# A six-stage network kernel: wide readings and a chunked ending in the time mixing, experts begun before their gates, masks of the attention moved ahead of the second batch row's split

**Trace summary.** One profiled execution on the slowest core, in us unless ns is written; L12 is line 12 of the kernel. 1 busy time (PEld: TensorE's weight loads), 2 busy tenths in 40 slices (PEclk: granted clock), 3 DMA queues, 4 the chain that ended last, 5 costly groups with the idle time before them and its releaser, 6 DMA issues.

```text
span 2097.1 us, 34056 instructions
## 1 busy us (share of the span) xinstructions
PE 1785.3 (85%) x11839; PEld 986.9 (47%) x11839; DVE 1339.2 (64%) x2433; ACT 921.6 (44%) x1571; POOL 402.8 (19%) x210
## 2 busy tenths in 40 slices
PE   3699899996976429998999799997779999979998
PEld 2122222233444301222222467775268888857776
DVE  4698889934565849998996321115589999831112
ACT  4047777783300312777777534342212222234443
POOL 3100000000033120000000000000099999700000
PEclk8579999998976756999999889998899999979999
DMA  5200101000000022110010000000021111000000
GB/s 168 100 23 34 43 34 41 25 12 13 0 0 0 4 91 80 40 37 34 34 43 12 31 11 20 10 20 0 3 101 61 60 43 61 1 21 20 20 20 20
DMA packets 45789, 72.93 MB, mean 35 GB/s; under 512 B 6958, under 2 KB 21320, under 8 KB 45640
## 3 DMA queue, kind: packets, MB, share of 16 engines
q1 hardware_dynamic: 44760, 70.44, 10.1%
q10 hardware_dynamic: 880, 0.56, 0.1%
HBM read 46.29 MB, written 16.26 MB: 30 GB/s over the span
## 4 chain that ended last, share of the span: by engine, by line
PE 44%; DVE 29%; POOL 11%; issue 9%; ACT 3%; DMA 2%; DVEq 0%; ACTq 0%; POOLq 0%; PEldq 0%
DVE attn_mx L546 19%; PE ps L1302 11%; POOL ssm_inj L1430 11%; PE ps L1294 11%; PE ps L688 5%; PE ps L661 4%; PE ps L1090 2%; PE ps L676 2%; ACT attn_prob L434 1%; DVE ssm_hst L1515 1%; PE ps L114 1%; DVE rwkv_state L980 1%; PE ps L1035 1%; DMA attn_KX<-attn_MR 1%; PE ps L716 1%
## 5 line engine op out<-in xcount | busy, mean ns | idle before, releaser
L546 DVE TENSOR_REDUCE attn_mx<-ps 128x1 f32<-128x512 f32 x1056 | 639.4, 683 | 73.8 <-PE ps L661 73.8
L434 ACT ACTIVATE attn_prob<-ps 128x686 f32<-128x686 f32 x768 | 527.0, 742 | 252.2 <-PE ps L676 251.9
L661 PE MATMUL ps<-attn_KX,attn_QX 64*128 64x512 bf16 x1024 | 372.8, 425 | 53.3 <-DMA attn_KX<-attn_MR 36.4
L1430 POOL TENSOR_TENSOR ssm_inj<-ssm_X,ssm_Br 128x1024 f32<-128x1024 f32 x128 | 300.4, 2387 | 67.5 <-DMA ssm_Br<-ssm_BD 67.5
L1264 DVE SCALAR_TENSOR_TENSOR x<-ps,moe_gate_e,x 128x128 f32<-128x128 f32 x256 | 72.1, 344 | 374.6 <-PE ps L1302 374.6
L1515 DVE TENSOR_TENSOR_SCAN ssm_hst<-ps,ssm_inj 128x1024 f32<-128x1024 f32 x128 | 293.2, 2291 | 22.3 <-POOL ssm_inj L1430 15.1
L688 PE MATMUL ps<-attn_prob,attn_VX 128*32 128x343 f32 x3072 | 305.6, 470 | 1.0 <-ACT attn_prob L434 1.0
L676 PE MATMUL ps<-attn_QX,attn_KX 64*128 64x343 bf16 x1536 | 263.2, 317 | 19.7 <-ACT attn_prob L434 11.2
L1209 ACT ACTIVATE moe_hid<-ps,moe_b 128x512 f32<-128x512 f32 x256 | 175.9, 687 | 235.9 <-PE ps L1294 235.9
L661 PEld LDWEIGHTS ps<-attn_KX,attn_QX 64*128 64x128 bf16 x1024 | 93.9, 94 | 384.3 <-DVE attn_mx L546 326.5
L1591 PEld LDWEIGHTS ps<-ssm_w_z,ssm_hst 128*128 128x128 f32 x2048 | 237.4, 193 | 60.7 <-DVE ssm_hst L1515 33.2
(11 more groups left out here) (296 smaller groups left out, 1183.6 us busy)
## 6 DMA issues: line engine op xcount, KB each, us to landing
ssm_Br<-ssm_BD SPq DMA_DIRECT2D x32, 512.0 KB, 4.7
attn_A<-attn_ast SPq DMA_DIRECT2D x16, 514.5 KB, 3.8
moe_W<-L_ffn_w SPq DMA_DIRECT2D x32, 256.0 KB, 3.0
attn_QX<-attn_QS SPq DMA_DIRECT2D x32, 255.8 KB
attn_KX<-attn_KS SPq DMA_DIRECT2D x32, 248.0 KB
attn_QS<-attn_qp SPq DMA_DIRECT2D x24, 264.0 KB, 4.0
attn_KS<-attn_kp SPq DMA_DIRECT2D x24, 256.0 KB, 3.5
x<-L_attn_x SPq DMA_DIRECT2D x4, 256.0 KB, 5.0
```

The lines of the kernel that those rows point to most:

```text
L434: nc.scalar.activation(prob[n % PR][:, :, :], ps[:, 2 * (n % 2):2 * (n % 2) + 2, 0:QC], ACT.Exp)\
L546: nc.vector.reduce_max(mx[:, half, col:col + 1], score[k % 3], AX_X).then_inc(score_free, 1)
L661: last = nc.tensor.matmul(score[k % 3], QX[slot][side(head), head, tile * P:(tile + 1) * P], KX[slot][side(head), head // 2, half * BANK:( ...
L1430: nc.gpsimd.tensor_tensor(inj[i % DT][:], X[:, d, cols], Br[n % RB][:, cols], ALU.mult).then_inc(inj_ready, 1)
```

**Old kernel.**

| | before |
|---|---|
| time, median of 3 runs (lowest to highest) | 2097.97 us (2094.54 to 2099.62) |
| the profiled execution: time, span | 2098.79 us, 2097.1 us |
| TensorE busy, share of the span | 1785.3 us, 85% |
| VectorE | 1339.2 us, 64% |
| ScalarE | 921.6 us, 44% |
| GpSimd | 402.8 us, 19% |
| mean granted TensorE clock | 0.898 of full speed |
| chain that ended last, by engine | PE 44%, DVE 29%, POOL 11%, issue 9%, ACT 3%, DMA 2% |

**Task.**

```python
# attention (twice): tokens are sorted by similarity to a global query
sim = (qg_n[None, None] * q_n).sum(-1).mean(-1)
sim = (sim - sim.min()) / (sim.max() - sim.min())
pos = sim > 0.9            # min and max over both batch rows
x_pos = masked_attn(pos); x_neg = masked_attn(~pos)
...
# time mixing: 16 heads of 8; k, v, r, g, w are projections of mixed tokens
def step(S, inp):
    r_t, k_t, v_t, wd_t = inp
    kv = k_t[:, :, :, None] * v_t[:, :, None, :]
    y = jnp.einsum('bhk,bhkj->bhj', r_t, S + u[None, :, :, None] * kv)
    S = S * wd_t[:, :, :, None] + kv
    return (S, y)
yn = (yg - mu) / jnp.sqrt(var + EPS)         # per head
out = (yn * ln_gamma + ln_beta) * g @ W_o
...
# experts (twice): 8 experts, the best 2 per token
logits = xf @ router_w + router_b
top_w, sel = jax.lax.top_k(logits, 2); gates = softmax(top_w)
acc = acc + (gelu(xf @ w1[i] + b1[i]) @ w2[i] + b2[i]) * gate_i
```

**Patch.** In the attention the second row's q and k are split after the masks have been computed and sent, the reduction over the partitions follows the first row's split, and the first row's remainder of q is taken before the similarity is computed. In the time mixing the value weights of all lanes are spread ahead by GpSimd, v is projected before g, the product with k is written in place in PSUM and scanned from there, one batch row at a time; the readings use a stationary 128x128 matrix and 512 moving columns, and accumulate all lanes into four banks. The ending works on four chunks of 512 columns, with the mean taken off by a matmul and the squares on ScalarE. GpSimd also forms r times k, g's mixed input and the bonus term. In the experts the router products are interleaved with the transposes, the first Gelus stand ahead of the exponential for the gates, and ScalarE's loop over the experts is unrolled with biases read in place.

The diff, cut to its core; longer runs of removed lines are left out and can be read in the kernel above.

```diff
             g.wait_ge(high_k, b + 1)
             nc.gpsimd.tensor_tensor(kf[:, b, :], kf[:, b, :], kpart[0][:, b, :], ALU.subtract).then_inc(rest_k, 1)
-            if b == 1:
+            g.wait_ge(mid_k, b + 1)
+            nc.gpsimd.tensor_tensor(kpart[2][:, b, :], kf[:, b, :], kpart[1][:, b, :], ALU.subtract).then_inc(low_k, 1)
+            if b == 0:
                 g.wait_ge(mm_ready, 1)
                 nc.gpsimd.partition_all_reduce(mm2a[:], mm2[:], P, env.rmax).then_inc(mm_all, 1)
...
+        def high_of_q(b):
+            a.wait_ge(padded, b + 2)
+            nc.scalar.activation(qpart[0][:, b, :], qf[:, b, :], ACT.Copy).then_inc(high_q, 1)
...
             if half and is_k:
                 a.wait_ge(proj_out, j + 1)
                 nc.scalar.activation(kpart[0][:, b, :], kf[:, b, :], ACT.Copy).then_inc(high_k, 1)
-                a.wait_ge(padded, b + 2)
-                nc.scalar.activation(qpart[0][:, b, :], qf[:, b, :], ACT.Copy).then_inc(high_q, 1)
                 if b == 0:
                     a.wait_ge(n2_ready, 1)
                     nc.scalar.activation(root[:], n2[:], ACT.Sqrt).then_inc(rn_ready, 1)
+                if b == 0:
+                    high_of_q(0)
+                    split_k(0)
                     split_q(0)
-                    split_k(0)
-        split_q(1)
-        split_k(1)
         a.wait_ge(masks_t, 1)
         nc.scalar.activation(mrow[:, :], bank[0][0:4 * NT, 0:P], ACT.Copy).then_inc(mrow_ready, 1)
         a.wait_ge(mrow_ready, 1)
...
             a.wait_ge(consts_out, 48)
         mask_rows(a, 0, 0)
         mask_rows(a, 1, 1)
+        split_k(1)
+        high_of_q(1)
+        split_q(1)
...
         pad(0)
+        rest_of(0)
...
-        rest_of(0)
-        pad(1)
         low_of(0)
...
+        pad(1)
         rest_of(1)
         low_of(1)
...
+        for j in range(D):
+            nc.gpsimd.tensor_copy(to_lane[:, j, :].rearrange("p (h k) -> p h k", k=D)[:, :, j:j + 1], same_head[:, :, j:j + 1])\
+                .then_inc(hs_ready, 1)
...
+            nc.gpsimd.tensor_tensor(rk[:, b, :], r_cm[:, b, :], k_cm[:, b, :], ALU.mult).then_inc(rk_ready, 1)
+        g.wait_ge(g_half, 1)
+        nc.gpsimd.tensor_tensor(mixed[0][:], mixed[0][:], xn[:], ALU.add).then_inc(mix_ready, 1)
+
+        for j in range(D):
+            for b in range(B):
+                if j >= 2:
+                    g.wait_ge(y_mm, B * (j - 2) + b + 1)
+                g.wait_ge(st_ready, B * j + b + 1)
+                nc.gpsimd.tensor_tensor(read[j % 2][:, b, :], state[j % 2][:, b, 0:T], r_cm[:, b, :], ALU.mult)\
+                    .then_inc(read_ready, 1)
+            if j == 2:
+                for c in range(NCH):
+                    g.wait_ge(bonus_out, c + 1)
+                    nc.gpsimd.tensor_tensor(part(bonus, c), part(bonus, c), part(v_cm, c), ALU.mult).then_inc(bonus_ready, 1)
...
+            if m == "g":
+                v.sem_inc(g_half, 1)
+            else:
+                nc.vector.tensor_tensor(dst[:], dst[:], xn[:], ALU.add).then_inc(mix_ready, 1)
         for i in range(2):
             ch(nc.vector.memset(state[i][:, :, 0:1], 0.0))
-        v.sem_inc(v_read, NCH)
-        v.sem_inc(y_mm, 2)
-        v.sem_inc(read_ready, 2)
         v.wait_ge(decay_step, 1)
...
+        v.wait_ge(proj_out, 2 * NCH)
+        for j in range(D):
+            for b in range(B):
+                values = ps[:, 4 + 2 * b:6 + 2 * b, :].rearrange("p k n -> p (k n)")
+                v.wait_ge(v_mm, B * j + b + 1)
+                nc.vector.tensor_tensor(values, values, k_cm[:, b, :], ALU.mult).then_inc(kv_ready, 1)
+                v.wait_ge(kv_ready, B * j + b + 1)
+                if j >= 2:
+                    v.wait_ge(read_ready, B * (j - 2) + b + 1)
+                nc.vector.tensor_tensor_scan(state[j % 2][:, b, 1:T + 1], wd_cm[:, b, :], values, 0.0, ALU.mult, ALU.add)\
+                    .then_inc(st_ready, 1)
...
+        def total(c):
+            v.wait_ge(bonus_ready, c + 1)
+            v.wait_ge(y_mm, B * (D - 1) + c // 2 + 1)
+            nc.vector.tensor_tensor(part(y, c), bank[c], part(bonus, c), ALU.add).then_inc(y_sum, 1)
+
+        def variance(c):
+            cols_c = slice(c * HPC, (c + 1) * HPC)
+            v.wait_ge(sq_ready, c + 1)
+            nc.vector.reduce_sum(stat[:, 0, cols_c], per_head(part(sq, c)), AX_X).then_inc(var_step, 1)
+            v.wait_ge(var_step, c + 1)
+            nc.vector.tensor_scalar(stat[:, 1, cols_c], stat[:, 0, cols_c], 1.0 / D, GN_EPS, ALU.mult, ALU.add).then_inc(var_ready, 1)
+
+        def normal(c):
+            v.wait_ge(root_ready, c + 1)
+            at = lambda k: stat[:, k, c * HPC:(c + 1) * HPC]
+            inverse_root(nc, ch, at(2), at(3), at(1), at(0))
+            nc.vector.tensor_tensor(per_head(part(yn, c)), per_head(bank[4 + c]),
+                                    stat[:, 2, c * HPC:(c + 1) * HPC].unsqueeze(2).broadcast_to([P, HPC, D]), ALU.mult)\
+                .then_inc(yn_ready, 1)
+
+        def gate(c):
             v.wait_ge(yn_cm, c + 1)
...
+            v.wait_ge(proj_out, 5 * NCH)
+            nc.vector.tensor_tensor(part(yg, c), part(y, c), part(g_cm, c), ALU.mult).then_inc(gated, 1)
+
+        def add(c):
+            v.wait_ge(out_mm, c + 1)
+            nc.vector.tensor_tensor(x[:, 4 * c:4 * c + 4, :], bank[4 + c].rearrange("p (t c) -> p t c", c=C), x[:, 4 * c:4 * c + 4, :],
+                                    ALU.add).then_inc(x_done, 1)
+
+        for t in range(NCH + 4):
+            for lag, stage in ((4, add), (3, gate), (2, normal), (1, variance), (0, total)):
+                if 0 <= t - lag < NCH:
+                    stage(t - lag)
...
+        def values(j, b):
+
+            if j:
+                t_.wait_ge(st_ready, B * (j - 1) + b + 1)
+            for c in (2 * b, 2 * b + 1):
+                last = nc.tensor.matmul(bank[4 + c], wv_rep[:, j, :], part(xv, c), start=True, stop=True)
+            last.then_inc(v_mm, 1)
+
+        def readings(j, b):
+
+            t_.wait_ge(read_ready, B * j + b + 1)
+            if j == 0:
+                t_.wait_ge(bonus_out, 2 * b + 2)
+            for c in (2 * b, 2 * b + 1):
+                last = nc.tensor.matmul(bank[c], to_lane[:, j, :], part(read[j % 2], c), start=(j == 0), stop=(j == D - 1))
+            last.then_inc(y_mm, 1)
...
+            if m == "v":
+                t_.wait_ge(hs_ready, D + 2)
+                values(0, 0)
+        t_.wait_ge(proj_out, 5 * NCH)
+        values(0, 1)
+        t_.wait_ge(scale_u, 1)
         t_.wait_ge(mix_read, FN * NCH)
...
+        for c in range(NCH):
+            t_.wait_ge(rk_ready, c // 2 + 1)
+            nc.tensor.matmul(bank[c], same_head_u[:], part(rk, c), start=True, stop=True).then_inc(bonus_mm, 1)
+        for j in range(D):
+            for b in range(B):
+                if j + 1 < D:
+                    values(j + 1, b)
+                readings(j, b)
...
-        a.wait_ge(gap_ready, 1)
-        nc.scalar.activation(ratio[:], gap[:], ACT.Exp).then_inc(ratio_ready, 1)
         a.sem_inc(gelu_done, FB)
...
+        a.wait_ge(b1_all_ready, 1)
+        for n in range(NE * NCH):
+            e, c = n // NCH, n % NCH
+            a.wait_ge(out_ready, n + 1)
+            for f in range(FB):
+                a.wait_ge(up_ready, n * FB + (f + 1))
+                nc.scalar.activation(hid[c % 2][:, f, :], bank[f], ACT.Gelu, bias=b1_all[:, e, f:f + 1]).then_inc(gelu_done, 1)
+            if n == 0:
+                a.wait_ge(gap_ready, 1)
+                nc.scalar.activation(ratio[:], gap[:], ACT.Exp).then_inc(ratio_ready, 1)
...
+        def route(k):
+            t_.wait_ge(ln.ready, k + 1)
+            for t in range(4 * k, 4 * k + 4):
+                last = nc.tensor.matmul(bank[6][:, t * NE:(t + 1) * NE], xn[:, t * P:(t + 1) * P], env.w["router"][:],
+                                        start=True, stop=True)
+            last.then_inc(logits_mm, 1)
+
+        for k in range(NCH):
+            ln.pe_chunk(t_, k)
+            if k:
+                route(k - 1)
+        route(NCH - 1)
```

More of the change, by code:

```diff
@@ L106, in pool, with pe_chunk @@
                 .then_inc(rstd_ready, 1)
+    def pe_chunk(t_, k):
+        if k >= 2:
+            t_.wait_ge(xn_ready, k - 1)
+        for j in range(4):
+            t_.wait_ge(xn_tm_ready, 4 * k + j + 1)
+            last = nc.tensor.transpose(banks[k % 2][:, j * P:(j + 1) * P], xn_tm[:, 4 * k + j, :], ident[:])
+        last.then_inc(transposed, 1)
     def pe(t_):
         for k in range(NCH):
[L110 to L115, removed]
+            pe_chunk(t_, k)
     def act(s):
@@ L123, in layer_norm @@
     ln.xn_tm = xn_tm
+    ln.pe_chunk = pe_chunk
     return ln
@@ L834, in rwkv @@
     xv = sb(f"{tag}_xv", [P, B, T], F32)
-    head_sum = sb(f"{tag}_head_sum", [P, H], F32)
-    wv_rep = [sb(f"{tag}_wv_rep{i}", [P, C], F32) for i in range(2)]
-    bonus = sb(f"{tag}_bonus", [P, NT, H], F32)
+    same_head = sb(f"{tag}_same_head", [P, H, D], F32)
```

(156 more changed lines are left out.)

109 lines of the change are left out of this document (28 added, 81 removed).

**Estimate beforehand.** The prediction saw the change acting in five stretches where waits between engines set the end. Time mixing 48 us, attention 16 us and experts 6 us made 70 us off: 2028 us, between 2006 and 2052 us.

**Outcome.** Run time went down by 3.1%.

The changed kernel takes 2029.99 us (median of 4 runs, 2024.93 to 2031.86) against 2096.26 us of the kernel before in the same comparison: ratio 0.9687, 95% interval 0.9674 to 0.970. The forecast was 2028 us. In the profiled execution (span 2023.2 us) TensorE is busy for 1763.2 us (87%), VectorE for 1327.1 us (66%), ScalarE for 922.8 us and GpSimd for 423.4 us, at a mean granted clock of 0.921 in place of 0.898.

What follows compares the result with a forecast made beforehand.

Steps and rivals of the forecast that it cites:

- the largest term: Time mixing: lane loop, matmuls ahead of it and ending together were to make the stage about 48 us shorter.
- two terms: Time mixing, to fall by about 48 us, and the two attention openings, to fall by 8 us each.
- its way to a slower kernel: GpSimd's reads slow scans, wide readings run at half clock: lane 14 us, attention gain hidden, near 2105 us; slower: chance 0.03.
- The pace that it forecast for VectorE: Time mixing lanes: with batch rows alternating, VectorE sets the pace, about 7.6 us a lane, 61 us in all.
- the window that it named: Time mixing: the lane loop of the kernel before, taken as 94 us with VectorE busy for 59 us.
- The stalls: Time mixing: the second row's first values and the bonus were to give back about 10 us.
- The ending was put at 29 us: Time mixing after the last scan: cut into chunks, TensorE and ScalarE working beside it, 29 us against 45 us.
- 8 us were counted for each opening: Both attention openings: masks leave earlier but first heads' loads end late, so 8 us off, twice.
- the masks' 10 us: Attention openings: mask rows were to leave some 10 us earlier.
- 3 us were forecast for each stage: Both expert stages: starting the first products before the gates gives about 3 us each, 6 us together.
- the first addition: Expert stages: gates were to bound the first addition once first products start earlier, leaving about 3 us gain.

**Why the prediction was right, and where a term was off.**

The prediction was 2028 us and the time is 2029.99 us. Its direction, its size and the order of its terms were right; the reason that it gave for the largest term was only part of the reason, and two terms were mis-sized in opposite directions. That it came within 2 us is therefore partly luck: it took 70 us off, and the two medians lie 66.3 us apart.

**The main cause.** The time mixing shrank from 213.0 to 159.2 us. With the old time mixing put back and all else as changed, the kernel took 2084.86 us, so 55 of the 66 us are its own. Its three parts gave 16.2 us ahead of the lanes, 21.9 us in the lanes and 15.7 us in the ending.

**The lanes: what was foretold, and what was missing.** The prediction held that scan, reading and values took turns, and that alternating batch rows would leave VectorE to set the pace. That is part of it. With both rows of a lane made to wait for each other the loop took 75.9 us in place of 66.1 us and the kernel 2043.24 us: the alternation is worth 10 us. Another part is where the product lies. With the product written to SBUF, and rows still alternating, scans grew from 2.29 to 3.16 us on the mean, the loop took 82.3 us and the kernel 2049.68 us. Twelve of the 16 scans there took 3.28 to 3.49 us beside GpSimd's readings or its bonus products, and the other four, with GpSimd idle, 2.29 us. The change writes the product in place in PSUM, and all 16 scans then take 2286 to 2291 ns beside the same readings. The prediction named this danger (GpSimd's readings slowing the scans) as its way to a slower kernel; it did not see that the diff removes it. The pace that it forecast for VectorE thus rested on a condition that its sum did not contain, and in this the prediction was lucky. The two undone parts, 10 and 16 us, add up to more than the 22 us, so part of the gain needs both.

The Trainium skill's page "SBUF — State Buffer", section "SBUF: two separate sides", says that VectorE and GpSimd share a pair of ports under an exclusive lock, taken for a whole instruction, and that a VectorE operation with two SBUF inputs contends for it against a GpSimd operation that reads SBUF. The traces agree: with both inputs in SBUF a scan issued 1.35 us before a reading's end took 3.49 us, and with one input in PSUM 2.29 us.

**Two explanations that fell.** Wide readings, the most visible part of the diff, did not speed the lanes: with 16-column readings, the same work with its sums left in another order, the loop took 66.6 us at the same clock of 0.97. That kernel took 2037.51 us; of its 7.5 us more, 3.2 us lie in the ending, at a lower clock, and the rest is not explained. And taking the weights' spread out of VectorE's queue in the kernel before gained 3.5 us of time and not 14 to 22 us. The 18.1 us for which the values had waited for the spread went, but with both rows still together the values then stood in TensorE's queue behind readings that waited 15.3 us for GpSimd. Scans with two SBUF inputs met GpSimd's readings there too (6.42 us for two in place of 4.47 us), but mostly off the chain that ended last.

**The size of that term.** 48 us were forecast for the stage, 53.8 us came. A lane was put at 7.6 us and measured about 7.0 us; that is 5 us over 8 lanes. Half of it is arithmetic: the two products of twice 0.69 us and two scans of 2.28 us that the prediction named make 7.3 us. The other half is that a whole-row product took 1.21 us and not twice 0.69 us. How its terms make 48 us is not written out either; they come near it with the loop's 88.0 us from the first product to the last scan, not with the 94 us of the window that it named, which runs past the last scan. The stalls were put at 10 us and measured 10.4 us. They are the second row's first values (4.0 us, behind GpSimd's 9.1 us of preparing), the bonus matmuls (1.6 us), and 4.8 us in the fifth lane, where GpSimd's four bonus products, 4.9 us together, hold up its readings and, in TensorE's queue, the values that stand behind these. The ending was put at 29 us and measured 29.9 us.

**The attention: a term too large.** 8 us were counted for each opening; the stages fell by 6.3 and 6.6 us, the openings themselves by 4.8 and 5.1 us. The prediction saw that the loads move at 50 GB/s and end late, and still let 8 us of the masks' 10 us through. The masks' lead (12 us as it came) is not what counts: in the second opening the first loads set out 3.8 us earlier (35.1 us into the stage in place of 38.9 us), and the scores could start 24.1 us after them, before the change 25.4 us. With the loads held behind the mask rows these land in 1.56 us, the scores could start 23.5 us after the first load, and the kernel takes 2038.64 us (one run). The gain turned into a longer wait of the mask rows, 15.44 us in place of 8.65 us, behind the same loads.

**The experts.** 3 us were forecast for each stage, 2.6 and 2.4 us came. As foretold, the gates bound it, though not through the first addition, as the prediction had it. The first Gelus end at 1150.71 us, and the exponential's table load delays the gates by 1.28 us. TensorE, after 1.21 us of idle time, starts the products with the expert's second matrix at 1154.63 us, when VectorE has given out a count that the program places behind the gates (L1290). These products do not read the gates; no run gave the count out earlier.

**What stays open.** The lead-in and the ending of the time mixing were not undone one at a time; their 16.2 and 15.7 us are read from the two traces. In the lead-in the bonus and value matmuls, with their copies and waits, from 561.86 to 574.75 us of the chain before, no longer stand ahead of the first lane. In the ending VectorE's busy time fell from 32.2 to 19.3 us and its passes run beside TensorE's and ScalarE's. What part each device of the ending has was not tried. Why the granted clock of the loop rose from 0.76 to 0.97 is open too, and with it how much of the 21.9 us is the clock's: the values of a lane took 5.2 to 6.7 us in most of the loop before, and 3.7 us at its start, at the full clock.

**What to carry to other kernels.**

Where VectorE and GpSimd are to work side by side, look at where VectorE's inputs lie before counting on the overlap: an in-place product in PSUM cost next to nothing here (1214 ns, and 1202 ns into SBUF) and kept the scan from waiting for GpSimd. Undo the parts of a joined change one at a time: the wide readings that gave it its name gave the lanes half a microsecond, and the place of one operand 16 us. When an early step is moved up ahead of a DMA, find out what that DMA will land behind, or the gain turns into a longer wait.

**What the runs showed of the hardware that was not expected.**

- A scan with both inputs in SBUF all but stops beside a reading of GpSimd: 3454 ns in the median against 2287 ns with one input in PSUM. It works both ways: GpSimd's four bonus products took 4.9 us beside scans from PSUM and 8.9 us beside scans from SBUF.
- TensorE's granted clock stood at 0.97 through a loop of 308 matmuls of which most have 16 columns, as through one of 137 with 512 columns. The loop before was granted 0.76; TensorE stood idle there for 1.4 to 2.1 us ahead of the values of most lanes. That gap alone does not explain it: with both rows of a lane together it was 1.94 us in four of the eight lanes, and the loop was granted 0.96.
- Mask rows of 8 KB and less, on a queue of their own, took 15.44 us when 1.0 MB of loads had been issued ahead of them on another queue, at 50 GB/s in all, and 1.56 us when none had.
